# First k and v pieces multiplied in fp32 as they land, in a two-block transformer kernel on eight cores

### Which function is being tuned?

```python
# x: (8, 128, 512), ctx: (8, 128, 512); all in float32; H=32 heads of 128 in the first attention
x = x + xattn0(layernorm(x), ctx, mask, pos_bias, ln_weight, w_q, w_k, w_v, w_out)
x = x + ffn0(layernorm(x), weight)            # rounded to int8 ranges
x = x + xattn1(layernorm(x), ctx, ctx, Wq, Wk, Wv, Wo)
x = x + ffn1(layernorm(x), lora_A, lora_B, W, bias, lora_weights)

def xattn0(hs, kv, mask, pos_bias, ln_weight, w_q, w_k, w_v, w_out):
    xn = hs * rsqrt(mean(hs**2) + 1e-5) * ln_weight
    q, k, v = heads(xn @ w_q.T), heads(kv @ w_k.T), heads(kv @ w_v.T)   # w_q, w_k, w_v: (4096, 512)
    score = softmax(where(mask, q @ k.T + pos_bias, -inf))
    return hs + where(mask, score, 0) @ v @ w_out.T                     # w_out: (512, 4096)
```

### Which lines change?

The first k and v pieces are no longer split. Each is loaded in four quarters (one chunk of the contraction each), and TensorE multiplies a quarter by the raw context in fp32 when it has landed. The context goes out first on the queue, then two quarters of k, then x. The norm weight is loaded as one row and spread over the partitions by a product of a row of ones with it, which VectorE reads from PSUM. The mask goes behind the first q piece. The warming products are 7 instead of 22, and the transposes of xn come behind the two projections. The setting of `ones` on GpSimd comes earlier.

```diff
+DIRECT = [("k", 0), ("v", 0)]
+SPLIT_PIECES = [p for p in PIECES if p[0] != "ffn" and p not in DIRECT]
...
-KEEP_START = 22
+KEEP_START = 7
...
         def lo_ready(piece):
+            if piece in DIRECT:
+                return done[piece[0]], 1
...
+        def part_landed(m, c):
+            return (part_in[m][c], 16) if c < DC - 1 else landed((m, 0))
...
+            def load_part(m, c):
+                cols = slice(c * GC, (c + 1) * GC)
+                sp.dma_start(source((m, 0))[:, cols], w0[L0_PIECES.index((m, 0))][:, cols])\
+                    .then_inc(part_landed(m, c)[0], 16)
+            sp.dma_start(craw[:, :, :], ctxT).then_inc(c_in, 16)
+            load_part("k", 0)
+            load_part("k", 1)
             sp.dma_start(y[:, :], x).then_inc(x_in, 16)
-            sp.dma_start(craw[:, :, :], ctxT).then_inc(c_in, 16)
-            load(("k", 0))
-            sp.dma_start(row_b[:, :], lnw.partition_broadcast(P)).then_inc(lnw_in, 16)
-            load(("v", 0))
+            load_part("k", 2)
+            load_part("k", 3)
+            sp.dma_start(row_b[0:1, :], lnw.unsqueeze(0)).then_inc(lnw_in, 16)
+            for c in range(DC):
+                load_part("v", c)
+            load(("q", 0))
             sp.dma_start(mask8[:, :].bitcast(U32), mask).then_inc(mask_in, 16)
-            load(("q", 0))
...
             copy(cT[0][:, :, :], craw[:, :, :], c_hi)
-            hi(("k", 0))
+            evac_k(0)
+            evac_v(0)
             act.wait_ge(xt_done, 1)
             copy(xT[0][:, :, :], pX[:, :].rearrange("p (c n) -> p c n", c=DC), x_hi)
-            hi(("v", 0))
-            evac_k(0)
             hi(("q", 0))
-            evac_v(0)
             evac_kT(0)
...
+            def project_direct(m):
+                bank = {"k": pK, "v": pV}[m]
+                pe.wait_ge(c_in, 16)
+                for c in range(DC):
+                    pe.wait_ge(*part_landed(m, c))
+                    mm = pe.matmul(bank[:, :], craw[:, c, :], source((m, 0))[:, c * GC:(c + 1) * GC],
+                                   start=(c == 0), stop=(c == DC - 1))
+                mm.then_inc(done[m], 1)
...
+            project_direct("k")
+            pe.wait_ge(ones_set, 1)
+            pe.wait_ge(lnw_in, 16)
+            pe.matmul(pA[:, :], ones[0:1, :], row_b[0:1, :], start=True, stop=True).then_inc(lnw_spread, 1)
+            project_direct("v")
             pe.wait_ge(xn_done, 1)
             transposes(pX, lambda c: xn[:, c * P:(c + 1) * P], xt_done)
-            project("k", 0)
             pe.wait_ge(y_init, 1)
             pe.matmul(pY[:, :], ident[:, :], y[:, :], start=True, stop=False)
-            project("v", 0)
+            project("q", 0)
             transpose_k(0)
-            project("q", 0)
             project("k", 1)
...
-            dve.wait_ge(lnw_in, 16)
-            dve.scalar_tensor_tensor(xn[:, :], h, r2[:, :], row_b[:, :], ALU.mult, ALU.mult).then_inc(xn_done, 1)
-            split(("k", 0))
+            dve.wait_ge(lnw_spread, 1)
+            dve.scalar_tensor_tensor(xn[:, :], h, r2[:, :], pA[:, :], ALU.mult, ALU.mult).then_inc(xn_done, 1)
             dve.wait_ge(x_hi, 1)
             sub_hi(xT[1][:, :, :], chunked(pX), xT[0][:, :, :], x_lo)
-            split(("v", 0))
```

More of the change, by code:

```diff
@@ L54 @@
 L0_PIECES = [p for p in PIECES if p[0] in "qkvo"]
-SPLIT_PIECES = [p for p in PIECES if p[0] != "ffn"]
+DIRECT = [("k", 0), ("v", 0)]
+SPLIT_PIECES = [p for p in PIECES if p[0] != "ffn" and p not in DIRECT]
 def hi_on(piece):
@@ L165, in build_program @@
         raw_in = [sem(f"raw_in{i}") for i in range(N_RAW)]
+        part_in = {m: [sem(f"{m}0_part{c}_in") for c in range(DC - 1)] for m in "kv"}
         c_in, x_in, lnw_in, mask_in = sem("c_in"), sem("x_in"), sem("lnw_in"), sem("mask_in")
@@ L169, in build_program @@
                                                                       "bias_in")]
-        stored = sem("stored")
+        stored, lnw_spread = sem("stored"), sem("lnw_spread")
         hi_sem = {e: sem(f"hi_{e}") for e in ("act", "dve")}
@@ L307, in power @@
                 pool.tensor_tensor(rs[i][:, :], ve[i][:, :], mhalf[:, :], ALU.pow).then_inc(rs_done, 1)
+            pool.memset(ones[:, :], 1.0).then_inc(ones_set, 1)
             pool.wait_ge(half_set, 1)
@@ L315, in _ @@
             pool.tensor_tensor(y[:, :], y[:, :], h, ALU.add).then_inc(y_init, 1)
-            pool.memset(ones[:, :], 1.0).then_inc(ones_set, 1)
             pool.memset(v1[:, :, HD1:HV], 1.0).then_inc(v1_ones, 1)
```

### Where does the old version spend its time?

The page is one execution under the profiler, slowest core; times in us unless marked ns, Lnnn a source line. Parts: engine busy times, 40 slices in busy tenths (PEclk is TensorE's granted clock), DMA queues, the critical chain, the costliest instruction groups (busy, mean ns, idle before and its releaser), DMA issues.

```text
span 201.9 us, 2499 instructions; the slowest of 8 cores (191.0 to 201.9 us)
## 1 busy us (share of the span) xinstructions
PE 184.8 (92%) x886; PEld 147.1 (73%) x889; DVE 146.2 (72%) x169; ACT 119.5 (59%) x207; POOL 88.5 (44%) x77
## 2 busy tenths in 40 slices
PE   6969999975996999999999999999969999999994
PEld 2345776854884888788888888888758556899863
DVE  1375859799968959767964973986996598866261
ACT  2157798995658557764873874887423515892110
POOL 2700205099539049139009108496881279180010
PEclk9999999999998688888888888888876888888688
DMA  5999999999999899998999799935004700000001
GB/s 148 254 301 350 341 343 337 290 299 322 248 293 311 300 335 314 342 300 250 253 256 331 250 306 297 259 149 188 3 0 162 253 3 0 0 0 5 0 0 52
DMA packets 7932, 42.64 MB, mean 211 GB/s; under 512 B 1136, under 2 KB 1392, under 8 KB 3312
## 3 DMA queue, kind: packets, MB, share of 16 engines
q1 hardware_dynamic: 7920, 42.49, 66.8%
HBM read 42.22 MB, written 0.26 MB: 210 GB/s over the span
## 4 chain that ended last, share of the span: by engine, by line
PE 58%; DVE 16%; DMA 10%; ACT 8%; POOL 5%; issue 2%; SPq 1%; ACTq 0%; DVEq 0%
DMA raw<-in_w 10%; PE pV L562 9%; PE pY L562 8%; PE pK L562 6%; PE pQ L562 6%; DVE w_lo L873 5%; ACT w_hi L386 5%; POOL w_lo L339 5%; PE pS L606 3%; PE pX L803 3%; PE pA L621 3%; DVE raw L961 3%; PE pX L585 2%; PE pY L827 2%; ACT Pr L421 2%
## 5 line engine op out<-in xcount | busy, mean ns | idle before, releaser
L339 POOL TENSOR_TENSOR w_lo<-raw,w_hi 128x512 fp32r<-128x512 f32 (+1 forms) x40 | 56.2, 1432 | 55.1 <-DVE w_hi L880 41.1
L873 DVE TENSOR_TENSOR w_lo<-raw,w_hi 128x2048 fp32r<-128x2048 f32 x26 | 66.9, 2586 | 8.8 <-ACT w_hi L386 8.7
L386 ACT ACTIVATE w_hi<-raw 128x2048 fp32r<-128x2048 f32 (+2 forms) x34 | 59.6, 1753 | 13.7 <-DMA raw<-in_w 13.7
L347 POOL TENSOR_TENSOR pb<-pb,mb 128x512 f32<-128x512 f32 x8 | 16.3, 2036 | 21.6 <-DMA pb<-in_pos_bias 21.6
L421 ACT ACTIVATE Pr<-S,nmax 128x128 f32<-128x128 f32 x32 | 12.4, 391 | 14.2 <-DVE nmax L929 14.2
L926 DVE TENSOR_TENSOR S<-pS,pb 128x512 f32<-128x512 f32 x8 | 5.5, 692 | 17.1 <-PE pS L606 17.1
L562 PE MATMUL pV<-w_lo,cT_hi 128*128 128x512 f32 x32 | 10.0, 439 | 2.6 <-POOL w_lo L339 1.9
L307 POOL TENSOR_TENSOR rs<-ve,mhalf 128x1 f32<-128x1 f32 x4 | 2.2, 558 | 21.9 <-DVE ve L890 21.9
L562 PE MATMUL pK<-w_hi,cT_hi 128*128 128x512 f32 (+1 forms) x36 | 11.0, 430 | 0.0
L562 PE MATMUL pK<-w_lo,cT_hi 128*128 128x512 f32 (+1 forms) x36 | 10.5, 416 | 0.4 <-DVE w_lo L873 0.4
L562 PE MATMUL pV<-w_hi,cT_hi 128*128 128x512 f32 x32 | 10.5, 457 | 0.2 <-ACT w_hi L386 0.2
(11 more groups left out here) (259 smaller groups left out, 386.4 us busy)
## 6 DMA issues: line engine op xcount, KB each, us to landing
raw<-in_w SPq DMA_DIRECT2D x32, 1024.0 KB, 9.9
pb<-in_pos_bias SPq DMA_DIRECT2D x8, 256.0 KB, 9.7
raw<-in_ffn_w SPq DMA_DIRECT2D x1, 1024.0 KB, 7.8
raw<-in_wq SPq DMA_DIRECT2D x1, 1024.0 KB, 6.7
raw<-in_wo SPq DMA_DIRECT2D x1, 1024.0 KB, 7.4
raw<-in_w1T SPq DMA_DIRECT2D x1, 1024.0 KB, 9.5
raw<-in_wkv SPq DMA_DIRECT2D x1, 768.0 KB, 7.2
y<-in_x SPq DMA_DIRECT2D x1, 256.0 KB, 3.2
```

The source lines that it names most:

```text
L339: ins = pool.tensor_tensor(part(piece, 1)[:, c * n:(c + 1) * n], src[:, c * n:(c + 1) * n], part(piece, 0)[:, c * n:(c + 1) * n].bitcast(F ...
L347: pool.tensor_tensor(bias, bias, mb[:, :].unsqueeze(1).to_broadcast([P, GH, P]), ALU.add)\
L386: act.activation(dst, src, ACT.Copy).then_inc(said, 1)
L873: dve.tensor_tensor(dst, src, hi.bitcast(F32), ALU.subtract).then_inc(said, 1)
```

### How fast was the old version?

| What | us |
|---|---|
| Time, median of 3 runs (lowest to highest) | 199.43 (197.8 to 202.59) |
| Profiled execution, span of the slowest core (core 4) | 201.9 |
| Profiled execution, spans of the eight cores | 191.0 to 201.9 |
| Busy in that span: TensorE products | 184.8 (92%) |
| VectorE | 146.2 (72%) |
| ScalarE | 119.5 (59%) |
| GpSimd | 88.5 (44%) |
| TensorE waiting for its first real product, up to | 11.8 |

### What happened to the run time?

Run time went up by 2.7%.

The changed kernel is slower. Its time is 204.46 us in the median of 4 runs (203.13 to 207.05), beside 200.57 us of the kernel before (4 runs, 197.80 to 202.59). The ratio is 1.0269, with a 95% interval from 1.0224 to 1.0313; at 198 us that is 5.3 us. The profiled execution took 203.13 us; its slowest core, core 7, has a span of 201.4 us.

The account below looks back on a forecast made before the run. Transfers were taken to bound the opening and TensorE the kernel from about 50 us on. With q landing 0.9 to 1.7 us earlier and added products off the path, 199.4 - 1.3 gave 198.1 us, range 194.6 to 201.6.

Parts of the forecast that it names:

- the TensorE stretch behind it shifts by the same: Behind q's landing: TensorE's work moves earlier by as much as q lands earlier, 0.9 to 1.7 us.
- The sum: Whole kernel: q's earlier landing shifts the TensorE stretch behind it equally; 199.4 - 1.3 gives 198.1 us.
- q lands 0.9 to 1.7 us earlier: Opening transfers: 0.9 us from the 256 KB broadcast becoming a 2 KB row, beyond that a faster start with many small packets.
- The direct products stay off the path: TensorE's opening: eight fp32 products, 8.2 us, run while pieces land and replace products of about the same length.
- VectorE's wait for the norm row: Opening, on VectorE: this 4.18 us wait goes, but q's transfer, not xn, sets the pace after it.
- The strongest way to slower: Opening: seven warming products, direct products at half rate, 16.3 us; q's product near 24 us; over 2% slower: chance 0.09.
- The gain of 1.3 us: Whole kernel: q's landing 0.9 to 1.7 us earlier carries to the end, 199.4 to 198.1 us.
- From about 50 us on TensorE is the bound: After the opening: TensorE busy in 25.00 of 25.00 us at 100 to 125 us, work the change does not touch.

### Why was the prediction wrong?

The prediction gave 198.1 us, between 194.6 and 201.6, with a change of less than 2% as the likeliest case. Measured was 204.46 us, a ratio of 1.0269 (1.0224 to 1.0313).

**The main cause.** The change moved the transpose of the first K block from ahead of q's product to behind it on TensorE, while ScalarE kept the copy of that transpose ahead of the hi part of the second k piece, which the second k product needs. On the slowest core ScalarE then waited 4.12 us at the copy, though the second k piece had landed at 23.2 us and its hi part could have run from there, and in the median over the cores the second k product started 6.7 us after q's first product where it had started 2.85 us after it. TensorE stood still for 2.5 us, and on four of the eight cores its granted clock fell behind that pause, in the worst stretches to 0.50 (1.2 GHz); on those four the next q product came 4.8 us behind the second k product, on the others 3.7. With the transpose put back alone the ratio to the kernel before was 0.9988 (0.9928 to 1.0049). With that one move made alone in the kernel before it was 1.0227 (1.0109 to 1.0345). With ScalarE's copy and hi part turned round, and TensorE's order left as changed, it was 1.0050 (0.9988 to 1.0113). The Trainium skill, on the page "TensorE: Matmul & The Clock Gate" (section "Architectural detail: the array is 16× 32×32, not 1× 128×128"), states that ScalarE's and VectorE's queues are strictly first in, first out. The trace agrees: a hi part whose data had landed at 23.2 us did not pass a copy that waited until 26.52.

**The step that failed: "the TensorE stretch behind it shifts by the same".** The sum took the stretch behind q's product as a block that moves as a whole. It is woven from the instruction lists of TensorE and ScalarE, and the change had reordered one of them inside it, so it grew: its first part, from q's product to the second k product, from 2.85 to 6.70 us. The move stood in the diff; the prediction spoke of the transposes of xn and not of this one.

**q lands 0.9 to 1.7 us earlier.** The forecast put this gain on the broadcast that goes and on a faster start. It did not come either: in the median over the cores q's piece landed near 18.5 us (16.3 to 19.8), where it had landed near 17.7 us. The stream carried 2.38 MB in its first 12 us, in the median over the cores, where it had carried 2.58 MB before with the broadcast in it. With k and v in whole transfers, and x ahead of k, it carried 2.80 MB, so the quarters and their order slow the start. In any case q's transfer no longer set the pace: ScalarE began q's hi part without a wait for a transfer, behind v's product and the transposes of xn.

**The direct products stay off the path if v's product and the transposes of xn end before q's hi part is ready, near 19 us.** They did not end before it. v's product ended and its copy began at 19.14 us in the median over the cores, xT followed, and q's product started at 22.07 us where it had started at 20.49. That is 1.6 us in the wrong direction, and by itself it cost nothing that can be measured: with the transpose in its place q's product still starts at 22.08 us, and the ratio is 0.9988. VectorE's wait for the norm row did not go either: it was 2.83 us on the slowest core, for the spreading product behind the k product on TensorE, and xn began at 16.00 us where it had begun at 10.99.

**The strongest way to slower, 203.3 us.** In it seven warming products are too few, the direct products run at half the rate, and q's product starts near 24 us. Its 1.39 us for the last seven warming products is the time of their weight loads; the products themselves ended 1.9 us after 7.77. The number was met, by two of the four runs, with 203.13 and 203.36 us, but by luck and not through this mechanism. For most of its length the k product did run at half the rate (5.4 to 6.5 us on seven cores, 3.60 us on the slowest core with 22 warming products), while v's product ran at the full one on seven cores (3.70 us), and q's product started at 22.07 us. With 22 warming products in the changed kernel q's product started at 20.32 us and the ratio was still 1.0264 (1.0181 to 1.0347).

**The gain of 1.3 us.** It is not in the change even without the misplaced transpose: the ratio was 0.9988 with the transpose put back, and 1.0012 (0.9952 to 1.0072) with 22 warming products as well. One reason is that this opening is no faster than the one before: with both mended the first scores came at 30.55 us, where they had come at 30.13 us. Another is that a lead need not last. The 22 warming products brought the first scores 1.6 us earlier than the transpose put back alone (30.55 for 32.13 us), and this lead was gone by VectorE's third addition of the position bias, which came at 58.3 us in both kernels, behind a stage in which TensorE waits for GpSimd.

**From about 50 us on TensorE is the bound.** The forecast read this from 25.00 busy us in 25 at 100 to 125 us. That row is of a core whose granted clock was 0.81 in this stretch. On the four cores of the same execution with a granted clock of 1.00 there, TensorE was busy in 23.6 to 23.7 of the 25 us, and in the profiled execution after in 22.2 to 23.4 on all eight. So the row does not show TensorE as the bound at the full clock: there it had pauses.

**What stays open.** The time does not follow the delay of the first scores evenly. With them 2.0 us late (the transpose put back alone) nothing measurable is lost; 3.6 us late (the move made alone in the kernel before) cost 2.27% and 6.2 us late (the changed kernel) cost 2.69%, with intervals that overlap. At VectorE's third addition of the bias the delays, beside the kernel before, were 0.9, 3.6 and 6.2 us. How much of a delay each later stage takes up was not separated, nor the wait of 2.5 us from the fall of the clock behind it.

### What carries over to other kernels?

When a change moves an instruction on one engine, look up who consumes it and what stands behind that consumer in its own list: a copy that waited 4.12 us here held up everything after it in its list, also work that was ready. An opening that starts 1 or 2 us sooner is worth that only if no later stage with its own pace absorbs it, so a gain is not to be carried from the first stage to the end of the span. A wait that the profile calls "issue" is best read against what ended just ahead of it on the other engines.

### What did the hardware show that was not expected?

With k and v cut to rows of 2 KB out of rows of 8 KB, and x behind half of k, the first 12 us of the stream were slower: 171 to 229 GB/s on the eight cores, with a median of 199, where whole pieces with x ahead of them had 230 to 242. On core 7 the slow slices lie at 3.4 to 7.9 us (58, 20, 75 and 120 GB/s); 2 KB packets right after them moved at 359 to 406, so the packet size alone does not explain it, and it stays open what does.

An fp32 product of 512 columns, which stands in the trace as two passes, took 0.85 us a pass in most of the first k product and 0.43 in the first v product on core 7, although the profile's granted clock read 1.00 in both stretches, at 8 to 12 and at 14 to 20 us. There the spacing of the passes told the rate, and the clock row did not.
